# Final rows added to the residual in SBUF by accumulating transfers in place of a ring of loads and TensorE sums; roots for two batches at a time

### What does this kernel compute?

```python
h = tok(x)                          # (64, 36, 256)
h = layernorm(h + attn(h))
x = h + causal_attn(rmsnorm(h)) @ wo
# for each token: the weighted outputs of its two chosen experts
moe = sum over the 2 chosen e of weight[e] * (silu(hn @ gate[e]) * (hn @ up[e])) @ down[e]
out = layernorm(h + (x + moe))      # (v - mean) / sqrt(var + 1e-5) over the 256 columns
```

### What does the change do?

In the attention loop, the V projection of the second layer stands ahead of the values product of the first layer on TensorE. In the tail, GpSimd issues for all batches a transfer that adds the first choice's rows to `sums` in SBUF, then for all batches one that adds the second choice's rows, the second of a batch after the first has landed. TensorE does nothing in the tail. Statistics and scaling read `sums`; the scaling writes in place. The small operations of the root are done for two batches at once (the ninth alone).

```diff
--- before.py
+++ after.py
@@ -891,12 +891,12 @@
                     if past(s - 3):
                         pe.wait_ge(rr_ready, s - 3)
                     project(1, Lb[1], s - 1)
+                if live(step, 2):
+                    project_v(1, Lb[2], s - 1, early)
                 if live(step, 1):
                     if past(s):
                         pe.wait_ge(AB[0]["z"], s)
                     values(0, Y, s)
-                if live(step, 2):
-                    project_v(1, Lb[2], s - 1, early)
                 if live(step, 4):
                     if live(step, 0):
                         pe.wait_ge(AB[0]["kx"], 2 * s + 2)
@@ -965,6 +965,9 @@
         sums = raw[0][:, 0:OUT_TILES * DIM].rearrange("p (g d) -> p g d", d=DIM)
         BATCHES = OUT_TILES // 2
         assert BATCHES * 2 == OUT_TILES
+        rows_in = y_in + y_placed + y_fetched[0:2]
+        rows_in_first = [0] * YRING + [16 * ((TILES - 1 - i) // 4 + 1) for i in range(4)] * 2
+        PAIRS = [(0, 2), (2, 4), (4, 6), (6, 8), (8, 9)]
         yrow = raw[1][:, 0:YRING * 4 * DIM].rearrange("p (i k g d) -> p i k g d", i=YRING, k=2, d=DIM)
         banks = [X[:, 0], X[:, 1], Y[:, 0], Y[:, 1]] + [b[:] for b in Lb]
         stats, mvs = sb("stats", [128, BATCHES, 2, 6]), sb("mvs", [128, BATCHES, 2, 2])
@@ -1106,13 +1109,15 @@
                     place(j, j % 4, j)
                 for i in range(4):
                     pool.wait_ge(y_placed[i], 16 * ((TILES - 1 - i) // 4 + 1))
-                for b in range(BATCHES):
-                    if b >= YRING:
-                        pool.wait_ge(bank_sum, b - YRING + 1)
-                    for k in range(2):
+                for k in range(2):
+                    for b in range(BATCHES):
+                        if k:
+                            pool.wait_ge(rows_in[b], rows_in_first[b] + 16)
+                        else:
+                            pool.wait_ge(base_loaded, 16)
                         r0 = k * TOKENS + b * 2 * TILE
-                        pool.dma_start(yrow[:, b % YRING, k], yk[r0:r0 + 2 * TILE, :].rearrange("(g r) d -> r g d", r=TILE))\
-                            .then_inc(y_in[b % YRING], 16)
+                        pool.dma_start(sums[:, 2 * b:2 * b + 2], yk[r0:r0 + 2 * TILE, :].rearrange("(g r) d -> r g d", r=TILE),
+                                       accum_op=ALU.add).then_inc(rows_in[b], 16)
 
             @block.scalar
             def _(act):
@@ -1146,20 +1151,21 @@
 
                 A.preload_act_table_set("natural_log_exp_and_others")
 
-                def put_rows(b):
-                    act.wait_ge(refined, min(6 * b + 7, 6 * BATCHES))
-                    for i in range(2):
-                        A.activation(sums[:, 2 * b + i], banks[b % 8][:, i * DIM:(i + 1) * DIM], ACT.Identity,
-                                     bias=off[:, b, i], scale=inv[:, b, i]).then_inc(out_ready, 1)
-
-                for b in range(BATCHES):
-                    act.wait_ge(r_aggr, GROUPS + 2 * b + 2)
-                    A.activation(lnv[:, b], mvs[:, b, :, 1:2], ACT.Ln, bias=eps[:, 0:1]).then_inc(n_ln, 1)
-                    act.wait_ge(n_ln, GROUPS + b + 1)
-                    A.activation(root[:, b], lnv[:, b], ACT.Exp, scale=-0.5).then_inc(n_y0, 1)
-                    if b:
-                        put_rows(b - 1)
-                put_rows(BATCHES - 1)
+                def put_rows(c):
+                    act.wait_ge(refined, 6 * c + 6)
+                    for b in range(*PAIRS[c]):
+                        for i in range(2):
+                            A.activation(sums[:, 2 * b + i], sums[:, 2 * b + i], ACT.Identity,
+                                         bias=off[:, b, i], scale=inv[:, b, i]).then_inc(out_ready, 1)
+
+                for c, (b0, b1) in enumerate(PAIRS):
+                    act.wait_ge(r_aggr, GROUPS + 2 * b1)
+                    A.activation(lnv[:, b0:b1], mvs[:, b0:b1, :, 1:2], ACT.Ln, bias=eps[:, 0:1]).then_inc(n_ln, 1)
+                    act.wait_ge(n_ln, GROUPS + c + 1)
+                    A.activation(root[:, b0:b1], lnv[:, b0:b1], ACT.Exp, scale=-0.5).then_inc(n_y0, 1)
+                    if c:
+                        put_rows(c - 1)
+                put_rows(len(PAIRS) - 1)
 
             @block.vector
             def _(dve):
@@ -1235,33 +1241,35 @@
                 split_at(1, TILES)
 
                 def statistics(b):
-                    dve.wait_ge(bank_sum, b + 1)
+                    dve.wait_ge(rows_in[b], rows_in_first[b] + 32)
                     for i in range(2):
-                        V.bn_stats(stats[:, b, i], banks[b % 8][:, i * DIM:(i + 1) * DIM]).then_inc(r_stat, 1)
+                        V.bn_stats(stats[:, b, i], sums[:, 2 * b + i]).then_inc(r_stat, 1)
                     for i in range(2):
                         dve.wait_ge(r_stat, GROUPS + 2 * b + 1 + i)
                         V.bn_aggr(mvs[:, b, i], stats[:, b, i]).then_inc(r_aggr, 1)
-                    dve.wait_ge(r_aggr, GROUPS + 2 * b + 2)
-                    V.tensor_scalar(ve[:, b], mvs[:, b, :, 1:2], LN_EPS, None, ALU.add).then_inc(refined, 1)
-
-                def refine(b, n):
-                    v, t, u, r, y = (x[:, b] for x in (ve, tq, uq, inv, root))
-                    dve.wait_ge(n_y0, GROUPS + b + 1)
+
+                def refine(c):
+                    b0, b1 = PAIRS[c]
+                    v, t, u, r, y = (x[:, b0:b1] for x in (ve, tq, uq, inv, root))
+                    dve.wait_ge(r_aggr, GROUPS + 2 * b1)
+                    V.tensor_scalar(v, mvs[:, b0:b1, :, 1:2], LN_EPS, None, ALU.add).then_inc(refined, 1)
+                    dve.wait_ge(n_y0, GROUPS + c + 1)
                     V.tensor_tensor(t, y, y, ALU.mult).then_inc(refined, 1)
-                    dve.wait_ge(refined, n + 1)
+                    dve.wait_ge(refined, 6 * c + 2)
                     V.tensor_tensor(t, t, v, ALU.mult).then_inc(refined, 1)
-                    dve.wait_ge(refined, n + 2)
+                    dve.wait_ge(refined, 6 * c + 3)
                     V.tensor_scalar(u, t, -0.5, 1.5, ALU.mult, ALU.add).then_inc(refined, 1)
-                    dve.wait_ge(refined, n + 3)
+                    dve.wait_ge(refined, 6 * c + 4)
                     V.tensor_tensor(r, u, y, ALU.mult).then_inc(refined, 1)
-                    dve.wait_ge(refined, n + 4)
-                    V.scalar_tensor_tensor(off[:, b], mvs[:, b, :, 0:1], -1.0, r, ALU.mult, ALU.mult).then_inc(refined, 1)
-
-                for b in range(BATCHES):
-                    statistics(b)
-                    if b:
-                        refine(b - 1, 6 * b - 4)
-                refine(BATCHES - 1, 6 * BATCHES - 5)
+                    dve.wait_ge(refined, 6 * c + 5)
+                    V.scalar_tensor_tensor(off[:, b0:b1], mvs[:, b0:b1, :, 0:1], -1.0, r, ALU.mult, ALU.mult).then_inc(refined, 1)
+
+                for c, (b0, b1) in enumerate(PAIRS):
+                    for b in range(b0, b1):
+                        statistics(b)
+                        if c and b == b0:
+                            refine(c - 1)
+                refine(len(PAIRS) - 1)
 
             @block.tensor
             def _(pe):
@@ -1337,25 +1345,6 @@
                 transpose_act(1, TILES)
                 down(0, TILES, col)
                 down(1, TILES, col)
-
-                def add_bank(b, src, start, stop):
-                    return T.matmul(banks[b % 8], ident[:], src, start=start, stop=stop)
-
-                def base(b):
-                    add_bank(b, sums[:, 2 * b:2 * b + 2].rearrange("p g d -> p (g d)"), True, False)
-
-                pe.wait_ge(base_loaded, 16)
-                pe.wait_ge(y_copied, TILES)
-                for b in range(8):
-                    base(b)
-                for b in range(BATCHES):
-                    if b >= 8:
-                        pe.wait_ge(out_ready, 2 * (b - 8) + 2)
-                        base(b)
-                    pe.wait_ge(y_in[b % YRING], 32 * (b // YRING + 1))
-                    for k in range(2):
-                        last = add_bank(b, yrow[:, b % YRING, k].rearrange("p g d -> p (g d)"), False, k == 1)
-                    last.then_inc(bank_sum, 1)
 
 
 def kernel(**inputs):
```

### What did one profiled run look like?

The page is one execution under the profiler, slowest core; times in us unless marked ns, Lnnn a source line. Parts: engine busy times, 40 slices in busy tenths (PEclk is TensorE's granted clock), DMA queues, the critical chain, the costliest instruction groups (busy, mean ns, idle before and its releaser), DMA issues.

```text
span 925.5 us, 20633 instructions
## 1 busy us (share of the span) xinstructions
PE 839.3 (91%) x6131; PEld 756.9 (82%) x6132; DVE 530.9 (57%) x1435; ACT 355.1 (38%) x942; POOL 548.2 (59%) x504
## 2 busy tenths in 40 slices
PE   5789799999999999999873599999999999999975
PEld 4568699999999999999763499999999999999941
DVE  1455476677776677776764454545454555455426
ACT  1435455656566656555644111121112111211115
POOL 2444466656766656766664897654646467783252
PEclk8989899999999999999996699999999999999999
DMA  6213522222222222221221634414141044442136
GB/s 207 56 33 116 209 78 59 74 64 64 65 78 58 74 64 65 64 64 51 61 59 45 193 143 153 153 29 147 34 153 33 24 153 145 138 144 85 56 110 215
DMA packets 61941, 88.28 MB, mean 95 GB/s; under 512 B 19381, under 2 KB 51690, under 8 KB 60884
## 3 DMA queue, kind: packets, MB, share of 16 engines
q1 hardware_dynamic: 49056, 41.29, 15.8%
q0 software_dynamic: 10352, 45.02, 14.1%
q10 hardware_dynamic: 2500, 1.55, 0.7%
HBM read 51.34 MB, written 22.80 MB: 80 GB/s over the span
## 4 chain that ended last, share of the span: by engine, by line
PE 75%; issue 6%; POOL 5%; SPq 5%; DMA 5%; DVE 2%; ACT 1%; ACTq 0%; POOLq 0%; DVEq 0%
PE L L780 6%; SPq L292 5%; PE X L1276 5%; PE X L1277 4%; PE X L1278 4%; PE L L1278 4%; PE Y L805 4%; PE L L1277 4%; PE L L1276 4%; PE X L805 4%; PE L L1300 4%; PE Y L1277 3%; PE Y L1276 3%; PE Y L1278 3%; PE L L757 3%
## 5 line engine op out<-in xcount | busy, mean ns | idle before, releaser
L1206 DVE CAST act_high<-L 128x512 fp32r<-128x512 f32 x86 | 53.7, 625 | 168.0 <-PE L L1300 168.0
L1053 POOL TENSOR_TENSOR w_high<-raw,nil 128x5376 fp32r<-128x5376 f32 x7 | 64.0, 9148 | 78.3 <-PE L L1278 78.3
L355 POOL TENSOR_TENSOR ot_low<-work,ot_high 128x216 fp32r<-128x216 f32 x44 | 28.2, 641 | 130.6 <-ACT ot_high L484 130.6
L1276 PE MATMUL L<-w_high,act_high 128*128 x301 | 92.0, 306 | 0.0
L344 POOL TENSOR_TENSOR work<-work 108x768 f32<-108x768 f32 x44 | 69.4, 1578 | 29.4 <-DMA work<-work 28.2
L780 PE MATMUL L<-work 128*128 128x128 f32 x616 | 81.8, 287 | 4.3 <-ACT xt_high L454 3.0
L1278 PE MATMUL L<-w_high,act_low 128*128 x301 | 85.3, 283 | 0.0
L1277 PE MATMUL L<-w_low,act_high 128*128 x301 | 85.0, 283 | 0.0
L1055 POOL TENSOR_TENSOR w_low<-raw,w_high 128x5376 fp32r<-128x5376 f32 x7 | 82.7, 11811 | 0.5
L780 PEld LDWEIGHTS L<-work 128*128 128x128 f32 x616 | 75.4, 199 | 8.3 <-ACT xt_high L454 6.1
L1127 ACT ACTIVATE sg<-Y 128x384 f32<-128x384 f32 x43 | 21.1, 491 | 148.4 <-PE Y L1278 148.4
(11 more groups left out here) (229 smaller groups left out, 2405.0 us busy)
## 6 DMA issues: line engine op xcount, KB each, us to landing
raw<-in_expert_w POOLq DMA_DIRECT2D x8, 2688.0 KB, 9.3
work<-work SPq DMA_DIRECT2D x396, 36.0 KB
work<-in_patches SPq DMA_DIRECT2D x22, 324.0 KB, 3.1
xa<-expert_rows_in SPq DMA_DIRECT2D x43, 128.0 KB, 2.1
yt<-expert_rows_out POOLq DMA_DIRECT2D x42, 128.0 KB, 2.4
raw<-token_rows_out POOLq DMA_DIRECT2D x18, 256.0 KB, 4.4
expert_rows_out<-rr SPq DMA_DIRECT2D x22, 128.0 KB
expert_rows_out<-hc SPq DMA_DIRECT2D x21, 128.0 KB, 1.7
```

Of the source, the lines that this page charges most:

```text
L1053: P.tensor_tensor(h, raw[e % RAW][:], nil[:].to_broadcast([128, EXPERT_COLS]), ALU.add).then_inc(high_part, 1)
L1206: V.tensor_copy(high, src).then_inc(high_done, 1)
L1276: T.matmul(ps, x[0], w_high, start=start, stop=False)
```

### What were the times without the change?

| | |
|---|---|
| time, median of 3 runs | 929.68 us (927.57 to 930.96) |
| the profiled execution: time, span | 927.23 us, 925.5 us |
| TensorE matmul busy | 839.3 us (91%) |
| VectorE, ScalarE, GpSimd busy | 530.9, 355.1, 548.2 us |
| share of the chain of waits, TensorE | 75% |
| share of it, GpSimd / DMA / VectorE / ScalarE | 5% / 5% / 2% / 1% |
| bytes moved | 88.28 MB, mean 95 GB/s |

### What was expected?

TensorE was taken to bound the attention loop, and a ring of loads, TensorE sums and statistics the tail. The terms summed to 929.7 - 3.1 - 2.5 = 924.1 us, 8 times in 10 between 917.5 and 934 us.

### What happened to the run time?

The edit hardly moved the run time (+0.42%).

The kernel takes 935.02 us (median of 20 runs, 930.81 to 937.74) where the kernel before takes 931.23 us (median of 20 runs beside it). The ratio is 1.0042, with a 95% interval of 1.0031 to 1.0054: slower by 0.3 to 0.5%. The profiled execution took 936.57 us, its span is 934.0 us.

A forecast was written before the change was run, and what follows sets the result against it.

The forecast's parts named there:

- 3.1 us from the swap in the attention loop: Attention loop: the second layer's V projection fills TensorE's gap ahead of the values product, 0.22 us in each of 14 steps.
- 2.5 us from the tail: Tail: minus 5 us from taking TensorE out, less 2.5 us of added queue time for accumulating transfers.
- the stated range: Whole kernel: 8 times in 10 between 917.5 and 934 us, likeliest 924 us.
- 15% more queue time: Tail: accumulating transfers must read their destination as well, taken as 2.5 us more on the software queue.
- Doubling: Tail: accumulation doubles the queue's 16 us, tail ends 11 us later, kernel about 938 us; slower in general had 0.22.
- its reading of the tail before: Tail before: last load lands at 913.87 us, TensorE sums two batches until 918.57; without TensorE minus 5 us.
- The pace of the issues: Tail: GpSimd issues 18 transfers at 0.73 us, plus some 0.3 us for each of nine waits; last out near 907.
- 7 to 8 us were forecast: Tail: the end follows the last landing by 7 to 8 us, as the last pair waits for its roots.
- the chain gets shorter by the gap: minus 3 us: Attention loop: filling TensorE's gap ahead of the values product shortens the chain by 0.22 us in each of 14 steps.

### Why was the prediction wrong?

The forecast was 924.1 us, 5.6 us less than before: 3.1 us from the swap in the attention loop and 2.5 us from the tail. Measured were 935.02 against 931.23 us, 3.8 us more, ratio 1.0042 (1.0031 to 1.0054), just above the stated range's end of 934.

**The main cause is the price of accumulation.** The 18 accumulating transfers move 4.72 MB at 195 GB/s with the DMA engines full; they hold the software queue for 30.5 us where the plain loads of before held it for 15.4 us. With the same transfers made plain, so that the rows overwrite the residual in place of being added to it, and nothing else changed, the queue was held 14.1 us, the tail fell from 37.7 to 30.2 us and the kernel took 927.57 us, 3.3 us less than before (ratio 0.9949, interval 0.9926 to 0.9973). So the new tail would be a gain if adding cost nothing. The prediction knew that "it must read its destination as well" and took 15% more queue time for it, 2.5 us, with no row behind the 15%. That step failed: the queue's time grew by 15 us. Doubling was named as the strongest way to the other side, at about 938 us.

The cost goes mainly by the byte: with rows of 2 KB in place of 1 KB, and 2736 packets in place of 4992, the rate was about 205 GB/s, the queue's time 27.2 us and the tail 36.3 us. The Trainium skill, page "Collectives: The Full Stack", section "The bandwidth ceiling: the fold count and why AG ≠ RS ≠ AR", says of reduce-scatter between cores that it reaches half the rate of all-gather not because of the addition but because each add needs two source reads. The ratio of 30.5 to 14.1 us is near that; that a second read is the reason here too is not shown.

**What of it reached the end.** A second step of the prediction failed, its reading of the tail before: that the last load had landed at 913.87 us and TensorE had two batches to sum behind it, so that taking TensorE out gives 5 us. The last load landed at 916.5 us, and behind it TensorE had one batch, 2.0 us. From the first issue the traces give:

| | before | after |
|---|---|---|
| until the last row transfer lands | 25.0 us | 28.8 us |
| from there until the last batch's statistics begin | 2.0 us | 0.1 us |
| statistics, root, scaling and store | 6.9 us | 8.9 us |

So the last landing comes 3.8 us later, taking TensorE out gives 2.0 us, and the end takes 2.0 us more: the tail is 3.8 us longer. The doubled queue was partly covered, since the queue of before was busy for 15.4 of its 25.0 us only; the 11 us that the doubling case named were too many for that reason. The pace of the issues was forecast too short as well: the last went out 17.0 us after the first, where 15.4 were reckoned. The first eight go out 0.73 us apart, but the second transfer of a batch waits for the landing of the first, and that came late: for the third batch it landed at 904.9 us, and the second transfer went out at 905.2 us.

The end of 8.9 us, where 7 to 8 us were forecast, comes from ScalarE: it writes the four rows of the pair before between the last root and the last rows. The pairing as a whole isn't to blame: with roots for one batch at a time the end took 6.8 us, but VectorE reached the last batch 4.1 us later, and the tail took 39.8 us. Issuing all the first transfers ahead of all the second ones isn't to blame either: with the two transfers of a batch five apart the last landing came 29.6 us after the first issue, the tail was 37.8 us and the kernel took 936.76 us.

**The swap gave nothing.** The prediction took the gap ahead of the values product for a wait for ScalarE's copy of the transposed probabilities, and the trace bears that out: the copy ended at 261.87 us and the product began at 261.97 us. The step "the chain gets shorter by the gap: minus 3 us" failed. Closing the gap of 0.22 us saved 0.47 us a step from start to start. But the values product now ends later, ScalarE's copy of its result with it, and behind that copy on ScalarE stands the copy of the transposed rows of the second layer, for which TensorE waits 0.43 us in each step in place of 0.08 us; that cost 0.34 us. A step kept 0.13 us: fifteen steps took 295.8 us in place of 297.7.

These 1.9 us did not reach the kernel's time. The swap alone, with the tail of before, made the kernel 933.25 us against 930.83 (ratio 1.0022, interval 1.0000 to 1.0044). In its trace the granted clock is 0.94 between 60 and 90 us, 0.83 between 90 and 120 and 0.70 between 460 and 540, against 1.00, 0.89 and 0.77 before; that is more time at 1.2 in place of 2.4 GHz. The first two figures stand in all six traces of kernels with the swap, and 1.00 and 0.89 in both without it; the third is 0.70 to 0.72 in five of the six and 0.77 in one. These are the stretches where TensorE has waited or thins out: in 90 to 120 us it stands idle for 7 us. The Trainium skill, page "TensorE: Matmul & The Clock Gate", Part 1, says that activity releases the throttle and that the point of change varies from run to run. The traces agree on the first: the clock is 0.50 between 510 and 520 us before, where TensorE is busy 0.66 of 10 us. On the second they agree for the first 60 us, where the clock was 0.86 and 0.91 in the two kernels with the loop of before, and not for 60 to 120 us.

Why this order goes with a longer lower level stays open. The profiled executions can't give the size, as each lies up to 4 us from its kernel's median. The mean clock of all runs can, as an estimate: it is lower with the swap with either tail (0.9572 against 0.9592, 0.9410 against 0.9427), which makes 3 to 4 us more at 1.2 GHz and costs at most 2 us, about what the loop had gained. That the swap is a loss beyond that is not shown.

**How the two sum.** The tail alone, with the loop of before, took 934.17 us (ratio 1.0026, interval 1.0003 to 1.0050) and is a loss. Putting the swap on top of it made 935.02 us, 0.9 us more, within the scatter. The ratios' excesses, 0.0022 and 0.0026, make the 0.0042 within their intervals.

### What carries over to other kernels?

The accumulating transfers into SBUF cost the queue about twice the plain ones, with rows of 1 or 2 KB. Reckon with that before they replace another engine's sums: in this tail, where the queue was already busy for 15.4 of 25.0 us, the last landing came 3.8 us later, and TensorE had only 2.0 us to give. (That they pay where the DMA engines are idle is a guess; no run shows it.) What an engine has left behind the last landing is read from the last transfer's own time of issue and landing: the chain of waits names only the landing that it passes through. And an instruction moved into a gap delays its successor: follow what waits for the successor's result on the other engines before the gap is booked as a gain.

### What did the runs show of the hardware?

- Accumulating transfers from DRAM into SBUF ran at 195 GB/s with 1 KB rows and about 205 GB/s with 2 KB rows; the same transfers made plain ran mostly at 280 to 370 GB/s.
- The first eight transfers went out 0.7 us apart, accumulating or plain. The records of the accumulating ones on GpSimd are 1.3 to 6.5 us long and overlap, so their sum of 22.4 us isn't the time that 18 issues take. With the queue empty, the first record is 1.31 us long with accumulation and 0.76 us without.
- Another order of two groups of products on TensorE went with up to 0.07 less granted clock in the stretches where it is least busy: between 60 and 120 us in all six traces, between 460 and 540 us in five of them. As an estimate from the mean clock of all runs that costs about as much as the order gained in the loop.
